# 1/sqrt on VectorE in eight instructions in place of eleven, in a graph network of two layers

## The chip, the cores and the metric

The kernel runs on one core of a Trainium2 chip. Its time is the device time of one execution in microseconds (us), the median of several. The engines in the profile are PE (TensorE, matrix products; PEld is its weight load), DVE (VectorE), ACT (ScalarE), POOL (GpSimd, which here does little but issue indirect DMAs: gathers and scatters of rows by an index) and SP (SyncE, which issues plain DMAs).

## The reference

There are 100,000 nodes with 64 features and 25,000 edges, sorted by destination. Each of two layers adds a message-passing term and normalises the rows.

```
edge_index = jnp.stack([src, dst])
x = _layernorm(x + _L0_gnn_ref(x, edge_index, edge_weight, edge_weight_n2, ...), axis=-1)
x = _layernorm(x + _L1_gnn_ref(x, edge_index, edge_attr_32, ...), axis=-1)
```

with `_layernorm(x) = (x - mean) / sqrt(var + 1e-5)`. The first layer computes Wh = x @ W + b, for every edge the cosine `dot / max(|Wr| |Wc|, 1e-8)` of the two end nodes' rows, and sums weighted rows over the edges of a node. The second puts both ends' rows and 32 edge features through two dense layers with silu, sums over the edges of a node, and puts the result and x through two more. So 1/sqrt is wanted for the variance of every row, twice, and for the product of two squared norms for every edge.

## The kernel before, in words

The 25,000 edges stand as 196 tiles of 128, in 49 groups of four tiles (G = 4). The 100,000 nodes stand as 98 chunks of 1,024 rows (R = 8 rows on each of 128 partitions). The program has these stages:

- Preparation: sorting the edges by source, weights, index tables (VectorE, to about 135 us). Meanwhile GpSimd gathers a row of x for every edge into a table, edge_rows.
- Early chunks: the first 24 chunks go through both layers as if a node had no edges (`early_steps`; the functions `dense_...` on each engine). SP stores the last pieces of edge_rows between the loads of these chunks.
- First pass (`body_a`, 49 groups and 4 more turns to empty the pipeline, written out in full by `straight`): in turn i GpSimd gathers two sets of four tiles for group i (`xg`, L449) and scatters the four tiles of group i - 4 (`prop_sums<-sm`, L453). VectorE computes the cosines and the running sums of the first layer. The other 74 chunks are woven in, six in four turns.
- Second pass (`body_b`, through `over_groups`, a loop with a step of four turns): the second layer for the nodes that have edges, in reverse order. In turn i GpSimd gathers four tiles (`xg<-prop_sums`, L449, after b_v of group i - 2) and scatters four of group i - 5 (`out_dram<-sm`, L457, after b_out). VectorE scans xt (L1287, a sum along the edges of a node, carried by `carry`), scans run (L1300), normalises rows of group i - 1 (`sqd`, which is the tile x1e, L1309), writes the output rows sm (L1312) and adds up the rows of group i (`wh`, L1317 and L1320, the latter after the gather of group i has landed).

All engines run their own instruction streams in the order written, and wait on semaphores. Every engine issues in order, so an instruction that waits holds up all behind it on that engine.

The root is `rsqrt_step(ch, k, n)`: step k of a chain over n columns, with the variances in rv, the root in ry and a work tile rw. In it v is rv, y is ry and w is rw. Each step waits for the one before (`ch.need(ch.root)`). Steps 0 and 1 make the guess from the bits (shift right by one, subtract from 0x5F3759DF), then come three Newton rounds of three steps (L1110, L1112, L1114). ROOT_STEPS is 11. Other work of VectorE is written between the steps: `dense_v` (vd, L1140), `dense_var1` and `dense_var2` (reductions into raw, L1146 and L1152), the reduction n2, and in `body_b` the two scans. The root is taken over 28 columns in the early chunks and the first pass, and over 12 in the second. B_STEPS is the number of semaphore counts that the loop of `body_b` adds in four turns: 4 x (1 + 11) = 48.

Of the kernel before, what the change touches and what calls it, by code (L numbers as in the profile page):

```python
# [5 lines left out]
I32 = mybir.dt.int32  # L6
BF16 = mybir.dt.bfloat16
ALU = mybir.AluOpType
# [23 lines left out]
def wait(eng, sem, value):  # L32

    if isinstance(value, int) and value <= 0:
        return
    eng.wait_ge(sem, value)
    eng.nop(nofuse=True)  # L37
# [1 line left out]

LAG, B_LAG = 5, 9  # L40

B_STEPS = 48


def over_groups(eng, groups, body, chain=None, per_pass=0, step=2, lag=LAG):
# [25 lines left out]
def gnn(nc, x, src, dst, edge_attr, edge_w, edge_w2, W, b, deg_coeff, coeff_param, scale_param,  # L71
# [42 lines left out]
    with ctx:  # L114
# [164 lines left out]
        def live(i):  # L279

            return not isinstance(i, int) or 0 <= i < GROUPS

        def alive(d):
            return not isinstance(d, int) or 0 <= d < CHUNKS
# [29 lines left out]
        def chunk_no(k, c, lag):  # L314

            return k * 6 + (EARLY + c - lag)
# [4 lines left out]
        def early_steps():  # L321
            return [(0, s - EARLY) for s in range(EARLY)]
# [583 lines left out]
        def _(dve):  # L906
            V = nc.vector
            TT, TS, STT, TTS = V.tensor_tensor, V.tensor_scalar, V.scalar_tensor_tensor, V.tensor_tensor_scan
# [180 lines left out]
            def r8(a):  # L1089
                return a[:, :].rearrange("p (r f) -> p r f", f=F)  # L1090
# [6 lines left out]
            def halves(a):  # L1097
                return a.rearrange("p g (h f) -> p (g h) f", f=F)

            def rsqrt_step(ch, k, n):  # L1100

                if k:
                    ch.need(ch.root)
                y, v, w = ry[:, 0:n], rv[:, 0:n], rw[:, 0:n]
                if k == 0:
                    ins = TS(w.bitcast(I32), v.bitcast(I32), 1, None, ALU.logical_shift_right)
                elif k == 1:
                    ins = TS(y.bitcast(I32), w.bitcast(I32), -1.0, float(0x5F3759DF), ALU.mult, ALU.add)  # L1108
                elif k % 3 == 2:
                    ins = TT(w, y, y, ALU.mult)  # L1110
                elif k % 3 == 0:
                    ins = STT(w, w, -0.5, v, ALU.mult, ALU.mult)  # L1112
                else:
                    ins = STT(y, w, 1.5, y, ALU.add, ALU.mult)  # L1114
                ch.root = ch.mark(ins)

            ROOT_STEPS = 11

            def variances(ch, cols):
                return ch.mark(TS(rv[:, cols], raw[:, cols], 1.0 / F, EPS_LN, ALU.mult, ALU.add))  # L1120
# [1 line left out]
            def dense_x1(k, c):  # L1122
                d = chunk_no(k, c, 2)
                if alive(d):
                    wait(dve, zd_set, d + 1)
                    wait(dve, vd_set, d - 1)
                    TT(r8(x1d[(EARLY + c) % 2]), r8(zd[(EARLY + c) % 2]), bc(ry[:, V1], F), ALU.mult).then_inc(x1d_set, 1)

            def dense_out(k, c):
                d = chunk_no(k, c, 5)  # L1130
                if alive(d):
                    wait(dve, od_out, d * 16)
                    TT(r8(od), r8(vd[(EARLY + c - 5) % 2]), bc(ry[:, V2], F), ALU.mult).then_inc(od_set, 1)

            def dense_v(k, c):
                d = chunk_no(k, c, 4)
                if alive(d):
                    wait(dve, od_ps, d + 1)
                    wait(dve, od_set, d - 1)
                    TT(vd[(EARLY + c) % 2][:, :], p_o[:, :], x1d[(EARLY + c) % 2][:, :], ALU.add).then_inc(vd_set, 1)  # L1140

            def dense_var1(k, c):
                d = chunk_no(k, c, 1)
                if alive(d):
                    wait(dve, sqd_set, d + 1)
                    V.tensor_reduce(raw[:, V1], r8(sqd), AXX, ALU.add).then_inc(var1_set, 1)  # L1146

            def dense_var2(k, c):
                d = chunk_no(k, c, 4)
                if alive(d):  # L1150
                    wait(dve, sqv_set, d + 1)
                    V.tensor_reduce(raw[:, V2], r8(sqv), AXX, ALU.add).then_inc(var2_set, 1)  # L1152
# [5 lines left out]
            def begin_roots(k, c):  # L1158
                wait(dve, var1_set, least(chunk_no(k, c, 2) + 1, CHUNKS))
                wait(dve, var2_set, least(chunk_no(k, c, 5) + 1, CHUNKS))  # L1160
                ch.need(variances(ch, slice(NE, NE + 2 * R)))

            for k, c in early_steps():
                if alive(chunk_no(k, c, 2)) or alive(chunk_no(k, c, 5)):
                    begin_roots(k, c)
                    for n in range(ROOT_STEPS):
                        rsqrt_step(ch, n, NE + 2 * R)
                        if n == 0:
                            dense_v(k, c)
                        if n == 6:  # L1170
                            dense_var1(k, c)
                        if n == 8:
                            dense_var2(k, c)
                    ch.need(ch.root)
                else:
                    dense_var1(k, c)
                    dense_var2(k, c)
                dense_x1(k, c)
                dense_out(k, c)

            def body_a(i, r, h, k):
# [5 lines left out]
                if roots:  # L1187
                    begin_roots(k, steps[0])
                    for n in range(ROOT_STEPS):
                        rsqrt_step(ch, n, NE + 2 * R)  # L1190
                        if n == 4:
                            dense_v(k, steps[0])
                    ch.need(ch.root)
                if old:
# [31 lines left out]
                if roots:  # L1226
                    for n in range(ROOT_STEPS):
                        rsqrt_step(ch, n, NE + 2 * R)
                        if n == 4:
                            dense_v(k, steps[1])  # L1230
                        if n == 8 and live(i):
                            V.tensor_reduce(n2[:, :, :].rearrange("p g h -> p (g h)"), halves(sq[:, :, :]), AXX, ALU.add)\
                                .then_inc(a_n2, 1)
                    ch.need(ch.root)
# [28 lines left out]
                if live(i):  # L1263
                    ch.need(t)

            straight(GROUPS, body_a, 4)
            dve.wait_ge(a_run, GROUPS)
            ch = Chain(dve, b_chain)

            def body_b(i, r, h, k):  # L1270
# [32 lines left out]
                if roots:  # L1303
                    for k in range(4, ROOT_STEPS):
                        rsqrt_step(ch, k, NE)
# [15 lines left out]

            over_groups(dve, GROUPS, body_b, ch, B_STEPS, step=4, lag=B_LAG)

# [26 lines left out]
```

## Time and profile before

| | us |
|---|---|
| median of 3 runs (lowest, highest) | 1644.87 (1643.56, 1649.91) |
| the profiled execution | 1644.58 |
| its span, first to last instruction | 1642.8 |
| VectorE busy | 1186.1 (72%) |
| GpSimd busy | 1184.2 (72%) |
| PE busy | 1123.3 (68%), mean granted clock 0.886 |

The span is what the trace covers; some 1.8 us of the execution's time lie around it. Busy shares are means over stages of different kinds, so the stages have to be read one by one: early chunks from about 135 to 290 us, the first pass to about 1067 us (its last scatter), the second pass to the end. In the timeline each line is an instruction with its start, its duration, its engine and its line in the program; the brackets hold the idle time of the engine ahead of it and what ended that.

### The profile page before, as it was taken

The page shows a single profiled execution, that of the slowest core. Times are in us where ns is not written, and L with a number is a line of the kernel's source. Part 1 is how long each engine was busy: PE and PEld are TensorE (multiplying, and loading weights), DVE is VectorE, ACT ScalarE, POOL GpSimd, SP SyncE. Part 2 cuts the span into 40 slices and gives each one's busy share as a digit, 9 for nine tenths or more (in the row PEclk, how much of TensorE's full clock was granted, in tenths as well). Part 3 has the DMA queues.
Part 4 walks back from the last instruction along what each step waited for, and adds up shares of the span by engine and source line. Part 5 has one row for each costly group of instructions (what it writes and reads, how often), then busy time and mean ns, then how long its engine had stood idle before and what let it go on. Part 6 is the DMA issues. An engine that isn't in the chain of part 4 may idle for free. (4 is left out here: it accounts for less than half of the span.)

```text
span 1642.8 us, 32043 instructions
## 1 busy us (share of the span) xinstructions
PE 1123.3 (68%) x6462; PEld 852.4 (52%) x6462; DVE 1186.1 (72%) x4072; ACT 739.6 (45%) x1573; POOL 1184.2 (72%) x1190
## 2 busy tenths in 40 slices
PE   0115667878778878777778777557777777777773
PEld 0103455666666666666667666334445444544541
DVE  7777777788777777777777777756666666666663
ACT  2003544565555555545545555334444444444441
POOL 7777775677777777777777777256777777777764
PEclk9999999999989989999989998768887888788786
DMA  8984444333333333333333333211111111111110
GB/s 181 357 339 134 138 139 130 90 94 100 91 86 91 96 85 93 94 86 88 98 86 88 88 92 85 62 42 32 37 36 34 34 35 35 33 35 36 34 24 12
DMA packets 130388, 146.74 MB, mean 89 GB/s; under 512 B 77396, under 2 KB 80097, under 8 KB 130118
## 3 DMA queue, kind: packets, MB, share of 16 engines
q1 hardware_dynamic: 78128, 77.98, 15.8%
q0 software_dynamic: 37632, 41.31, 11.7%
q10 hardware_dynamic: 14486, 25.90, 4.1%
q8 instruction: 48, 0.79, 0.2%
q14 instruction: 94, 0.77, 0.2%
HBM read 65.11 MB, written 80.48 MB: 89 GB/s over the span
## 5 line engine op out<-in xcount | busy, mean ns | idle before, releaser
L457 POOL DMA_INDIRECT out_dram<-sm,out_at x196 | 211.0, 1077 | 95.1 <-issue 59.4
L453 POOL DMA_INDIRECT prop_sums<-sm,sum_at x196 | 198.2, 1011 | 91.3 <-issue 53.6
L449 POOL DMA_INDIRECT xg<-edge_rows,edge_at x196 | 189.3, 966 | 72.6 <-issue 71.1
L449 POOL DMA_INDIRECT xg<-prop_sums,dst_at x196 | 190.9, 974 | 70.3 <-issue 59.5
L449 POOL DMA_INDIRECT xg<-in_x_dram,src_at x196 | 195.8, 999 | 60.2 <-issue 58.8
L449 POOL DMA_INDIRECT y_all<-in_x_dram,dst_i x196 | 192.6, 983 | 59.6 <-issue 59.6
L571 PE MATMUL p_t<-x1t,wt 128*128 128x512 f32 x196 | 110.6, 646 | 96.3 <-ACT x1t L765 96.3
L537 PEld LDWEIGHTS p_e<-z_w,xdt 128*128 128x128 f32 x784 | 121.6, 221 | 5.5
L537 PE MATMUL p_e<-z_w,xdt 128*128 128x128 f32 x784 | 121.1, 305 | 0.0
L756 ACT ACTIVATE sqd<-p_e 128x512 f32<-128x512 f32 x98 | 58.5, 597 | 138.8 <-PE p_e L537 117.1
L1112 DVE SCALAR_TENSOR_TENSOR rw<-rw,rv 128x28 f32<-128x28 f32 (+1 forms) x459 | 83.6, 182 | 40.3 <-DVE rw L1110 1.2
L1110 DVE TENSOR_TENSOR rw<-ry 128x28 f32<-128x28 f32 (+1 forms) x459 | 83.2, 181 | 40.3 <-DVE ry L1114 0.5
L1114 DVE SCALAR_TENSOR_TENSOR ry<-rw,ry 128x28 f32<-128x28 f32 (+1 forms) x459 | 82.0, 179 | 41.7 <-DVE rw L1112 1.8
L537 PEld LDWEIGHTS p_o<-n_w,hd 128*128 128x128 f32 x784 | 108.0, 199 | 3.7
L537 PE MATMUL p_o<-n_w,hd 128*128 128x128 f32 x784 | 108.5, 283 | 0.0
L681 PE MATMUL p_t<-ident,sqd 128*128 128x128 f32 x196 | 36.2, 315 | 104.4 <-DVE sqd L1309 104.4
L877 ACT ACTIVATE sq<-wh 128x512 f32<-128x512 f32 x49 | 30.9, 630 | 162.8 <-DVE wh L1320 162.8
L772 ACT ACTIVATE hd<-p_t,bn_col 128x512 f32<-128x512 f32 x98 | 67.0, 684 | 69.3 <-PE p_t L571 69.2
L571 PEld LDWEIGHTS p_t<-x1t,wt 128*128 128x128 f32 x196 | 30.6, 197 | 119.1 <-issue 119.1
L697 PE MATMUL p_z<-x1d,wt 128*128 128x512 f32 x98 | 90.9, 1028 | 0.0
L596 PE MATMUL p_t<-ident,xg 128*128 128x128 f32 x196 | 38.3, 330 | 66.6 <-DMA xg<-edge_rows,edge_at 66.6
L1248 DVE TENSOR_TENSOR_SCAN run<-links,run,p_x 64x512 f32<-64x512 f32 x48 | 61.0, 1271 | 30.0 <-ACT links L839 29.9
(241 smaller groups left out, 3160.2 us busy)
## 6 DMA issues: line engine op xcount, KB each, us to landing
prop_sums<-y_all SPq DMA_DIRECT2D x49, 512.0 KB
xd<-in_x_dram SPq DMA_DIRECT2D x98, 256.0 KB
out_dram<-od ACTq DMA_DIRECT2D x98, 256.0 KB
edge_rows<-y_all SPq DMA_DIRECT2D x14, 686.0 KB, 3.9
prop_sorted<-sm SPq DMA_DIRECT2D x49, 128.0 KB
xd<-prop_sorted SPq DMA_DIRECT2D x25, 128.0 KB
y_all<-in_x_dram,dst_i POOLq DMA_INDIRECT x196, 3.4
xg<-in_x_dram,src_at POOLq DMA_INDIRECT x196
```

Of the source, the lines that this page charges most:

```text
L449: nc.gpsimd.indirect_dma_start(to, None, table, bass.IndirectOffsetOnAxis(ap=index, axis=0))\
L453: nc.gpsimd.indirect_dma_start(table, bass.IndirectOffsetOnAxis(ap=index, axis=0), of, None)\
L457: nc.gpsimd.indirect_dma_start(table, bass.IndirectOffsetOnAxis(ap=index, axis=0), of, None, bounds_check=N - 1, oob_is_err=False).then_in ...
L537: last_mm = mm(p[:, s], left[:, s], right, start=False, stop=k == 3)
L571: mm(p_t[:, :], wt[:, 7, :], x1t[:, :], start=True, stop=True).then_inc(hd_ps, 1)
L697: mm(p_z[:, :], wt[:, 5, :], ht, start=True, stop=True).then_inc(b_m_ps, 1)
L756: A(sqd[:, :], p_e[:, :], ACT.Square).then_inc(sqd_set, 1)
L772: A(hd[:, :], p_t[:, :], ACT.Silu, bias=bn1_col[:, :]).then_inc(hd_set, 1)
L1110: ins = TT(w, y, y, ALU.mult)
L1112: ins = STT(w, w, -0.5, v, ALU.mult, ALU.mult)
L1114: ins = STT(y, w, 1.5, y, ALU.add, ALU.mult)
L1248: TTS(run[1 - q][:, :], links[:, :], p_x[0:F, :], 0.0 if isinstance(i, int) and i == 1 else run[q][:, G * P - 1:G * P], ALU.mult, ALU.add)\
```

## The change

The guess is made in one instruction: the bits of rv, read as an integer, times -0.5 plus 0x5F3759DF, written as the bits of ry. Then comes one step of higher order with fitted constants, four instructions (y*y, times v, a quadratic in that in two instructions, the last of which multiplies by y), and one Newton round with fitted constants, three instructions. ROOT_STEPS goes from 11 to 8 and B_STEPS from 48 to 4 x (1 + 8) = 36. The work written between the steps is put at earlier step numbers.

```diff
--- before.py
+++ after.py
@@ -39,7 +39,7 @@
 
 LAG, B_LAG = 5, 9
 
-B_STEPS = 48
+B_STEPS = 36
 
 
 def over_groups(eng, groups, body, chain=None, per_pass=0, step=2, lag=LAG):
@@ -1099,22 +1099,27 @@
 
             def rsqrt_step(ch, k, n):
 
+
                 if k:
                     ch.need(ch.root)
                 y, v, w = ry[:, 0:n], rv[:, 0:n], rw[:, 0:n]
                 if k == 0:
-                    ins = TS(w.bitcast(I32), v.bitcast(I32), 1, None, ALU.logical_shift_right)
-                elif k == 1:
-                    ins = TS(y.bitcast(I32), w.bitcast(I32), -1.0, float(0x5F3759DF), ALU.mult, ALU.add)
-                elif k % 3 == 2:
+                    ins = TS(y.bitcast(I32), v.bitcast(I32), -0.5, float(0x5F3759DF), ALU.mult, ALU.add)
+                elif k in (1, 5):
                     ins = TT(w, y, y, ALU.mult)
-                elif k % 3 == 0:
-                    ins = STT(w, w, -0.5, v, ALU.mult, ALU.mult)
+                elif k == 2:
+                    ins = TT(w, w, v, ALU.mult)
+                elif k == 3:
+                    ins = STT(w, w, -3.3344078063964844, w, ALU.add, ALU.mult)
+                elif k == 4:
+                    ins = STT(y, w, 4.997385501861572, y, ALU.add, ALU.mult)
+                elif k == 6:
+                    ins = STT(w, w, -0.02647693082690239, v, ALU.mult, ALU.mult)
                 else:
-                    ins = STT(y, w, 1.5, y, ALU.add, ALU.mult)
+                    ins = STT(y, w, 0.5632793307304382, y, ALU.add, ALU.mult)
                 ch.root = ch.mark(ins)
 
-            ROOT_STEPS = 11
+            ROOT_STEPS = 8
 
             def variances(ch, cols):
                 return ch.mark(TS(rv[:, cols], raw[:, cols], 1.0 / F, EPS_LN, ALU.mult, ALU.add))
@@ -1167,9 +1172,9 @@
                         rsqrt_step(ch, n, NE + 2 * R)
                         if n == 0:
                             dense_v(k, c)
+                        if n == 4:
+                            dense_var1(k, c)
                         if n == 6:
-                            dense_var1(k, c)
-                        if n == 8:
                             dense_var2(k, c)
                     ch.need(ch.root)
                 else:
@@ -1188,7 +1193,7 @@
                     begin_roots(k, steps[0])
                     for n in range(ROOT_STEPS):
                         rsqrt_step(ch, n, NE + 2 * R)
-                        if n == 4:
+                        if n == 2:
                             dense_v(k, steps[0])
                     ch.need(ch.root)
                 if old:
@@ -1226,9 +1231,9 @@
                 if roots:
                     for n in range(ROOT_STEPS):
                         rsqrt_step(ch, n, NE + 2 * R)
-                        if n == 4:
+                        if n == 2:
                             dense_v(k, steps[1])
-                        if n == 8 and live(i):
+                        if n == 5 and live(i):
                             V.tensor_reduce(n2[:, :, :].rearrange("p g h -> p (g h)"), halves(sq[:, :, :]), AXX, ALU.add)\
                                 .then_inc(a_n2, 1)
                     ch.need(ch.root)
```

The streams of PE, ScalarE and SP are the same as before. On VectorE 2919 rows become 2556. In a turn of the second pass VectorE has this behind its first scan (of xt), before (ry, rv and rw are the root's tiles, run is the second scan, sqd is x1e):

```order
L1110 TENSOR_TENSOR rw<-ry 128x12
L1294 COPY carry<-xt 64x1
L1112 SCALAR_TENSOR_TENSOR rw<-rw,rv 128x12
L1300 SCALAR_TENSOR_TENSOR run<-od,run,p_x 64x512
L1114 SCALAR_TENSOR_TENSOR ry<-rw,ry 128x12
L1110 TENSOR_TENSOR rw<-ry 128x12
L1112 SCALAR_TENSOR_TENSOR rw<-rw,rv 128x12
L1114 SCALAR_TENSOR_TENSOR ry<-rw,ry 128x12
L1110 TENSOR_TENSOR rw<-ry 128x12
L1112 SCALAR_TENSOR_TENSOR rw<-rw,rv 128x12
L1114 SCALAR_TENSOR_TENSOR ry<-rw,ry 128x12
L1309 TENSOR_TENSOR sqd<-wh,ry 128x512
```

and after:

```order
L1109 TENSOR_TENSOR rw<-ry 128x12
L1111 TENSOR_TENSOR rw<-rw,rv 128x12
L1299 COPY carry<-xt 64x1
L1113 SCALAR_TENSOR_TENSOR rw<-rw 128x12
L1305 SCALAR_TENSOR_TENSOR run<-od,run,p_x 64x512
L1115 SCALAR_TENSOR_TENSOR ry<-rw,ry 128x12
L1109 TENSOR_TENSOR rw<-ry 128x12
L1117 SCALAR_TENSOR_TENSOR rw<-rw,rv 128x12
L1119 SCALAR_TENSOR_TENSOR ry<-rw,ry 128x12
L1314 TENSOR_TENSOR sqd<-wh,ry 128x512
```

Ahead of the first scan there is one step of the root in both. Between the scans there are three steps and the copy of carry in both; the first of the three in the version before (L1108, ry from rw) stands just ahead of the first row shown. Behind the second scan there are four steps in place of seven, and then sqd.

In a turn of the first pass (the second root of a turn with two) VectorE has before:

```order
L1106 TENSOR_SCALAR rw<-rv 128x28
L1108 TENSOR_SCALAR ry<-rw 128x28
L1110 TENSOR_TENSOR rw<-ry 128x28
L1112 SCALAR_TENSOR_TENSOR rw<-rw,rv 128x28
L1114 SCALAR_TENSOR_TENSOR ry<-rw,ry 128x28
L1140 TENSOR_TENSOR vd<-p_o,x1d 128x512
L1110 TENSOR_TENSOR rw<-ry 128x28
L1112 SCALAR_TENSOR_TENSOR rw<-rw,rv 128x28
L1114 SCALAR_TENSOR_TENSOR ry<-rw,ry 128x28
L1110 TENSOR_TENSOR rw<-ry 128x28
L1232 TENSOR_REDUCE n<-sq 128x8
L1112 SCALAR_TENSOR_TENSOR rw<-rw,rv 128x28
```

and after:

```order
L1107 TENSOR_SCALAR ry<-rv 128x28
L1109 TENSOR_TENSOR rw<-ry 128x28
L1111 TENSOR_TENSOR rw<-rw,rv 128x28
L1145 TENSOR_TENSOR vd<-p_o,x1d 128x512
L1113 SCALAR_TENSOR_TENSOR rw<-rw 128x28
L1115 SCALAR_TENSOR_TENSOR ry<-rw,ry 128x28
L1109 TENSOR_TENSOR rw<-ry 128x28
L1237 TENSOR_REDUCE n<-sq 128x8
L1117 SCALAR_TENSOR_TENSOR rw<-rw,rv 128x28
L1119 SCALAR_TENSOR_TENSOR ry<-rw,ry 128x28
```

Here vd<-p_o,x1d comes behind the third step and not behind the fifth, and the reduction n<-sq behind the sixth of eight and not behind the ninth of eleven.

## Rows read from the trace of the kernel before

**Rows 1.** the page: busy time of each engine; the chain that ended last, by line
```profile
PE 1123.3 (68%) x6462; PEld 852.4 (52%) x6462; DVE 1186.1 (72%) x4072; ACT 739.6 (45%) x1573; POOL 1184.2 (72%) x1190
PE p_z L697 5%; PE p_o L691 3%; DVE sqd L1309 2%; PE p_t L681 2%; ACT x1d L896 2%; DVE ry L1114 2%; DVE rw L1110 2%; DVE rw L1112 1%; DVEq L26 1%; DVE ry L1108 0%; PE p_o L530 0%; PE p_d L685 0%; DVEq L37 0%; DVE wh L1320 0%; ACT sq L877 0%
```

**Rows 2.** GpSimd by line, 1120 to 1620 us: xcount, busy, mean ns, idle before
```profile
L457 POOL DMA_INDIRECT out_dram<-sm,out_at x185 | 200.1, 1082 | 81.8 <-issue 56.9 <-DVE sm L1312 24.8
```

**Rows 3.** by stretch: us, busy of PE, PEld, DVE, ACT, POOL (instructions), granted clock, DMA, GB/s
```profile
1114.80:1586.10 471.30, 351.94 (x1554) 233.76 (x1554) 319.86 (x903) 204.49 (x431) 353.27 (x345) 0.81 0.15 34
342.00:1027.30 685.30, 536.38 (x3597) 446.71 (x3598) 524.86 (x1982) 370.66 (x798) 524.44 (x528) 0.93 0.34 91
```

**Rows 4.** the timeline, 1343 to 1355 us: start us, us, engine, line, operation
```profile
1343.84 0.94 POOL L449 DMA_INDIRECT xg<-prop_sums,dst_at  x1 [0.30 <-issue]
...
1350.28 1.43 POOL L449 DMA_INDIRECT xg<-prop_sums,dst_at  x1 [0.30 <-issue]
...
1351.60 1.27 DVE L1300 TENSOR_TENSOR_SCAN run<-od,run,p_x 64x512 f32<-64x512 f32 x1
...
1352.02 0.97 POOL L449 DMA_INDIRECT xg<-prop_sums,dst_at  x1 [0.31 <-issue]
...
1352.80 0.14 DVE L1114 SCALAR_TENSOR_TENSOR ry<-rw,ry 128x12 f32<-128x12 f32 x1
...
1354.42 0.17 DVE L1114 SCALAR_TENSOR_TENSOR ry<-rw,ry 128x12 f32<-128x12 f32 x1
```

**Rows 5.** the timeline, where GpSimd waits longest, in brackets the idle time ahead
```profile
278.36 0.94 POOL L449 DMA_INDIRECT xg<-edge_rows,edge_at  x1 [13.16 <-issue]
...
331.81 0.99 POOL L453 DMA_INDIRECT prop_sums<-sm,sum_at  x1 [7.04 <-DVE sm L1261]
...
1038.68 0.96 POOL L453 DMA_INDIRECT prop_sums<-sm,sum_at  x1 [11.58 <-DVE sm L1261]
...
1114.82 1.02 POOL L457 DMA_INDIRECT out_dram<-sm,out_at  x1 [6.71 <-DVE sm L1312]
```

**Rows 6.** the chain at 1074 us, then the timeline at 1584 to 1596 us
```profile
1074.64 3.02 DMA xg<-prop_sums,dst_at
...
1584.82 0.94 POOL L449 DMA_INDIRECT xg<-prop_sums,dst_at  x1 [0.30 <-issue]
...
1595.75 0.41 DVE L1320 TENSOR_TENSOR wh<-xg,y_all 128x256 f32<-128x256 f32 x1
```

**Rows 7.** the timeline, VectorE's line and the GpSimd instruction started in it
```profile
306.75 0.68 DVE L1133 TENSOR_TENSOR od<-vd,ry 128x512 f32<-128x512 f32 x1
...
307.00 1.29 POOL L449 DMA_INDIRECT xg<-in_x_dram,src_at  x1 [0.30 <-issue]
...
1609.84 1.28 DVE L1287 TENSOR_TENSOR_SCAN xt<-links,carry,x1d 64x512 f32<-64x512 f32 x1 [1.14 <-ACT x1d L896]
...
1609.98 1.94 POOL L457 DMA_INDIRECT out_dram<-sm,out_at  x1 [0.30 <-issue]
```

**Rows 8.** the timeline, two steps of a root in the first pass, a wait
```profile
315.22 0.19 DVE L1112 SCALAR_TENSOR_TENSOR rw<-rw,rv 128x28 f32<-128x28 f32 x1
...
315.51 0.19 DVE L1114 SCALAR_TENSOR_TENSOR ry<-rw,ry 128x28 f32<-128x28 f32 x1
...
1047.12 1.27 DVE L1248 TENSOR_TENSOR_SCAN run<-links,run,p_x 64x512 f32<-64x512 f32 x1 [1.89 <-ACT links L839]
```

**Rows 9.** the timeline of the early chunks
```profile
234.78 0.69 DVE L1127 TENSOR_TENSOR x1d<-zd,ry 128x512 f32<-128x512 f32 x1 [0.24 <-DVE ry L1114]
...
241.32 0.69 DVE L1127 TENSOR_TENSOR x1d<-zd,ry 128x512 f32<-128x512 f32 x1 [0.24 <-DVE ry L1114]
...
244.04 0.60 PE L563 MATMUL p_x<-ident,x1d 128*128 128x128 f32 x4
```

**Rows 10.** the timeline at 1498 to 1502 us, VectorE
```profile
1498.78 0.41 DVE L1320 TENSOR_TENSOR wh<-xg,y_all 128x256 f32<-128x256 f32 x1
...
1501.92 1.29 DVE L1287 TENSOR_TENSOR_SCAN xt<-hd,carry,x1d 64x512 f32<-64x512 f32 x1
```

## The prediction

> **What bounds the kernel now.** I read the page first (busy time, chain), then the stretches of the timeline that the chain names, then GpSimd's own timeline from end to end, and last VectorE's against it. No engine is busy over 72%, and VectorE and GpSimd tie [rows 1]. For a reader the point is that GpSimd's 72% is a full engine in the middle of both passes: each of its indirect DMAs takes 0.94 to 1.02 us (0.975 on average where VectorE leaves it alone) and is followed by 0.30 us in which nothing is waited for [rows 2, 4]. So a slot costs about 1.28 us. An edge group of the first pass has 12 slots (15.3 us), one of the second pass has 8 (10.24 us). In the first pass GpSimd waits for VectorE only before its first scatter (7.04 us) and in the last three groups (11.58 us is the longest) [rows 5]; between them 528 instructions fill 685.3 us, 1.298 us each [rows 3]. In this middle VectorE has time to spare.
>
> The second pass is different. From GpSimd's first scatter (1114.8) to its last gather (1586.1) 344 slots take 471.3 us, 10.96 us a group and not 10.24 [rows 3, 5]. The 31 us above 344 x 1.28 = 440.3 are of two kinds. Busy time is 353.3, which is 16.9 over 345 x 0.975: pushes, below. The other 14 us are waits for VectorE's sm [rows 2]. Here the page's chain runs through VectorE, its steps on ry and rw, then PE's p_t, p_o and p_z, then ScalarE's x1d and back [rows 1]. The last gather of a group is issued 10.9 us before VectorE reads it, where the first group shows a landing after 3.02 us, 3.1 with the start of the read [rows 6]. So VectorE's loop sets the pace of the second pass, GpSimd runs some 7.8 us ahead and stands now and then at the scatter until sm is written.
>
> **The pushes.** When a GpSimd DMA starts while VectorE's scan xt<-...,carry,x1d runs, it ends 0.8 us after the scan's end: started 0.14 us into a 1.28 us scan it took 1.94 us in place of 0.98 [rows 7]. The scan that reads p_x from PSUM doesn't do this: a gather started 0.4 us into it took 0.97 [rows 4, 7]. In the first pass the same is done by od<-vd,ry, a 0.68 us tensor-tensor with both inputs in SBUF: a gather started 0.25 us into it took 1.29, and ended 0.86 us after it [rows 7]. The small steps of 0.17 us end too soon to matter.
>
> The Trainium skill ("SBUF — State Buffer", Who interferes with whom) says that a VectorE instruction with two SBUF inputs contends with a GpSimd instruction that reads SBUF, which these rows agree with; it also infers that tensor_tensor does not hold up descriptor generation, which the 1.29 us gather contradicts. By that second rule no push would be left to grow, and the sum would be the first rival below.
>
> **The change, part by part.** Three steps of eleven go in every call of the root. The new first step reads the bits of rv and writes ry, so rw<-rv goes; two later ones go with the third Newton round. The new steps are of the same shapes on the same tiles, so I price each at the old spacing. Start to start a step costs (1354.42 - 1352.80) / 6 = 0.27 us with 12 columns [rows 4] and 0.29 us with 28 [rows 8]. A call is shorter by 0.82 us in the second pass, by 0.87 us in the first. In the second pass all three go between the scan of p_x and sqd; ahead of the first scan there is one step as before, between the scans three and the copy as before. Nothing lies over these steps there, and PE waits for sqd: the loop gets the full 0.82 us. The moved pieces (vd after the third step and not the fifth, var1, var2 and n2 likewise) issue the same work, and no queue but VectorE's changes its order; I price the moves at 0, between -0.2 and +0.2 us a call, since an inserted 0.69 us instruction hides one 0.1 us gap between steps wherever it stands.
>
> Early chunks (24, up to about 290 us), 0 us. Their period of 6.54 us is a loop of PE and ScalarE. VectorE's x1d ends at 242.01 and PE takes it up at 244.04, 2.0 us later, since PE does p_o and p_e first [rows 9]. The last store of edge_rows is queued on SP behind these chunks' loads, and GpSimd stands 13.16 us for it [rows 5]. If that cover were not there, 24 x 0.87 = 21 us would be on offer, and at most those 13 could go; I keep that for the range.
>
> First pass. Middle: 0, GpSimd is full. VectorE's pieces shift against the slots, so the pushes change: over 1.298 - 1.28 = 0.018 us x 528 = 10 us are spent on them now, so I take 0 with -8 to +5. Filling: four calls lie between the first product of group 0 (about 293) and the sm that GpSimd waits 7.04 us for, 4 x 0.87 = 3.5 us, less what turns into waits for ScalarE, of which there are some already (one of 1.89 us in the last groups) [rows 8]. I take three of four, 2.6 us. Emptying, from the last gather to the last scatter: again four calls and the same kind of waits, 2.6 us (0 to 3.5). Together 5.2 us.
>
> Second pass. Filling, 4 calls up to the first scatter, all on the chain: 3.3 us. Emptying, 4 calls after the last gather's group: 3.3 us. Between them VectorE's loop, which sets the 10.96 us now, would fall to 10.96 - 0.82 = 10.14. That is less than GpSimd's 10.24 plus pushes, so GpSimd becomes the bound and its waits go. What is late next is the gather. The lead of 10.9 - 3.1 = 7.8 us is eaten, and it is a gain at the end: the last group is taken up 3.1 us after its gather and not 10.9 [rows 6]. What GpSimd gains in between depends on the pushes. With a slot grid of 1.28 us and a scan of 1.27, nearly always one start falls into the scan; at chance phases the mean push is 1.1 x 1.1 / 2 / 1.28 = 0.47 us. The lead lasts 7.8 / (10.24 + 0.47 - 10.14) = 14 groups. After that the scan hangs on the gather: 3.1 us to the read, 3.14 more to the scan when nothing else is late [rows 6, 10], together 6.24 us after the last gather's start, and the next group's first gather starts 6.44 us after it [rows 4]: 0.2 us into the scan, a push of 0.9 us. In periods in which PE stands at the half clock the scan comes later and misses that start. Bounds are 0 and 0.96 [rows 7]; I take 0.6 for the other 29 groups, nearer to the pushed row. Pushes: 14 x 0.47 + 29 x 0.6 = 24 of the 31 us, so 7 gained. The second pass gains 3.3 + 7.0 + 7.8 + 3.3 = 21.4 us.
>
> Sum: 5.2 + 21.4 = 26.6 us. The profiled execution took 1644.58 us with a span of 1642.8, 0.3 us under the median of 1644.87, so no correction: **1618 us**, 1.6% less.
>
> **Rivals.** (1) VectorE stays the bound of the second pass, because GpSimd gets in step with the faster loop and is pushed little. For it: a period near 8 slots makes a push of nothing possible. Against it: just under 10.24 us the grid slips back into the scan. Then all 52 calls count, 52 x 0.82 = 42.6, with 5.2 in the first pass: 1597 us. Should the early chunks shorten too, it is lower.
> (2) GpSimd takes back the gain: the push locks at 0.9 us. 14 x 0.47 + 29 x 0.9 = 32.7 us, 1.7 more than is lost there now; the second pass gains 3.3 - 1.7 + 7.8 + 3.3 = 12.7, the first 2.6, and 2 go in more pushes there: 1631 us. For it: the 6.24 against 6.44 us above. Against it: the granted clock of 0.81 delays PE's branch in some of the periods [rows 3].
> (3) Slower. The first pass has 6 chunks in 4 groups, and x1d and od, back to back, can each catch a slot. If every one of the 98 - 24 = 74 pairs pushed a slot by 0.45 us (a start as early in od as the 0.14 us of the scan row), that is 33 us against 10 now, 23 more. With (2) in the second pass: 1631 - 2 + 23 = 1652 us. It decides, with (2), from a mean push of about 0.35 us a pair on, where the other 15 us are used up. Against it: the pairs stand at six phases in a cycle.
> (4) No change within measurement: the pushes grow by what is saved, some 1640 us, between (2) and (3).
>
> **How the numbers follow.** My forecast 60%, (1) 15%, (2) 16%, (3) 3%, (4) 6%. The forecast's own range is 1609 to 1627. What this kernel's measurement tells from no change is 0.5%, 8.2 us. Under 1636.6 are the forecast, (1) and most of (2): 0.88. Within: 0.09. Slower: 0.03. The range takes in (2) and most of (1): 1600 to 1634.
>
> **What would show it.** Right: in the second pass GpSimd never waits for sm between 1120 and 1560 and VectorE waits at wh<-xg for a DMA in the later groups; scan-to-sqd falls from 5.14 to about 4.3 us; GpSimd's instructions under the scan stay at 1.2 to 1.9 us; from 340 to 1020 us GpSimd's slots stay at 1.30 us. Wrong: early chunks with a period under 6.5 us, GpSimd still waiting for sm in mid-pass, or GpSimd's mean time in the first pass above 1.02 us.

## The result, and the profile after

| | before | after |
|---|---|---|
| median of 5 runs each (lowest, highest), us | 1648.15 (1643.56, 1649.91) | 1618.91 (1616.4, 1620.72) |
| ratio after to before, 95% interval | | 0.9828 (0.9808 to 0.9848) |
| the profiled execution, us (span) | 1644.58 (1642.8) | 1620.72 (1618.9) |

The kernel is 1.7% faster; 1618 us was forecast. The two profiled executions lie 23.9 us apart and the medians 29.2, since the profile of before is of an execution near the fast end and that of after of the slowest of its five. The page of the version after, its busy times, and the chain that ended last by engine and by line, where [rows 1] had VectorE, PE and ScalarE:

```profile
PE 1119.0 (69%) x6462; PEld 850.9 (53%) x6462; DVE 1100.5 (68%) x3613; ACT 736.5 (45%) x1573; POOL 1191.6 (74%) x1190
...
POOL 18%; issue 12%; PE 1%; DVE 1%; ACT 0%; DMA 0%; POOLq 0%; DVEq 0%; ACTq 0%
...
POOL xg L449 10%; POOL out_dram L457 8%; DMA xg<-prop_sums,dst_at 0%; PE p_o L691 0%; POOLq L457 0%; PE p_w L663 0%; PE p_w L665 0%; PE p_e L670 0%; POOL prop_sums L453 0%; DVE sqd L1314 0%; PE p_z L697 0%; DVE wh L1325 0%; ACT sq L877 0%; DVE rw L1109 0%; DVE xt L1292 0%
```

VectorE has 85.6 us less to do, and the chain now runs along GpSimd's gathers and scatters. The two mid-passes of the version after, as in [rows 3] (us; busy of PE, PEld, DVE, ACT, POOL with instructions; granted clock; DMA share; GB/s). Here and below the first row goes from GpSimd's first scatter to its last gather of the first pass, the second likewise in the second pass, so a row holds 528 or 344 slots:

```profile
334.10:1023.50 689.40, 536.15 (x3610) 447.01 (x3610) 488.67 (x1788) 375.06 (x803) 528.53 (x528) 0.92 0.34 90
1116.90:1575.00 458.10, 346.28 (x1587) 229.35 (x1585) 303.25 (x791) 203.90 (x440) 353.21 (x344) 0.84 0.16 35
```

The 344 slots of the second pass take 458.1 us, where the version before has 471.2 for the same stretch. The 528 of the first take 689.4 against 685.1 (331.8 to 1016.9 in the version before): 4.3 us more, and GpSimd's busy time, 528.5 against 524.2, is where they are. Where GpSimd waited in [rows 5], now, and at the end of the gathers, as in [rows 6] (L1325 is the old L1320, L1317 the old L1312):

```profile
281.85 0.94 POOL L449 DMA_INDIRECT xg<-edge_rows,edge_at  x1 [14.67 <-issue]
...
334.14 0.99 POOL L453 DMA_INDIRECT prop_sums<-sm,sum_at  x1 [5.71 <-DVE sm L1266]
...
1116.98 1.02 POOL L457 DMA_INDIRECT out_dram<-sm,out_at  x1 [5.88 <-DVE sm L1317]
...
1573.76 0.94 POOL L449 DMA_INDIRECT xg<-prop_sums,dst_at  x1 [0.30 <-issue]
...
1576.33 0.46 DVE L1325 TENSOR_TENSOR wh<-xg,y_all 128x256 f32<-128x256 f32 x1 [1.74 <-DMA xg<-prop_sums,dst_at]
```

VectorE takes up the last group 2.6 us after its last gather's start, and not 10.9, and it waits 1.74 us for the DMA. One turn of the second pass, where [rows 4] had a gather of 1.43 us (L1292 is the scan of xt, L1314 sqd):

```profile
1402.42 0.69 DVE L1314 TENSOR_TENSOR sqd<-wh,ry 128x512 f32<-128x512 f32 x1 [0.17 <-DVE ry L1119]
...
1403.02 0.94 POOL L449 DMA_INDIRECT xg<-prop_sums,dst_at  x1 [0.31 <-issue]
...
1405.60 0.44 DVE L1325 TENSOR_TENSOR wh<-xg,y_all 128x256 f32<-128x256 f32 x1 [1.76 <-DMA xg<-prop_sums,dst_at]
...
1408.61 1.28 DVE L1292 TENSOR_TENSOR_SCAN xt<-od,carry,x1d 64x512 f32<-64x512 f32 x1
...
1409.47 1.22 POOL L449 DMA_INDIRECT xg<-prop_sums,dst_at  x1 [0.30 <-issue]
...
1413.11 0.69 DVE L1314 TENSOR_TENSOR sqd<-wh,ry 128x512 f32<-128x512 f32 x1 [0.17 <-DVE ry L1119]
```

Scan to sqd is 4.50 us in this turn and 4.31 in the median of all turns (5.14 before). VectorE stands 1.76 us for the gather that was started at 1403.02. The scan starts 5.59 us after that gather, and the next group's first gather 0.86 us into the scan: it takes 1.22 us, a push of 0.24. In six turns a gather starts early in the scan and is pushed by about 0.9 us:

```profile
1387.47 1.28 DVE L1292 TENSOR_TENSOR_SCAN xt<-x1t,carry,x1d 64x512 f32<-64x512 f32 x1 [0.56 <-ACT x1d L896]
...
1387.71 1.83 POOL L449 DMA_INDIRECT xg<-prop_sums,dst_at  x1 [0.30 <-issue]
```

GpSimd's waits for sm are gone between 1120 and 1560 us, and sqd comes every 10.7 us.

### The profile page after: what moved, and what is told of

Read it like the earlier page. It is cut to its first block and busy times, and to the rows that moved or that the text cites. A ratio compares the mean times of both kernels' runs of the same rounds, so it can differ in the third digit from the quotient of the medians.

```text
span 1618.9 us, 31005 instructions
## 1 busy us (share of the span) xinstructions
PE 1119.0 (69%) x6462; PEld 850.9 (53%) x6462; DVE 1100.5 (68%) x3613; ACT 736.5 (45%) x1573; POOL 1191.6 (74%) x1190
## 5 line engine op out<-in xcount | busy, mean ns | idle before, releaser
L453 POOL DMA_INDIRECT prop_sums<-sm,sum_at x196 | 203.2, 1037 | 88.8 <-issue 57.9
L449 POOL DMA_INDIRECT xg<-prop_sums,dst_at x196 | 203.1, 1036 | 65.4 <-issue 60.6
L457 POOL DMA_INDIRECT out_dram<-sm,out_at x196 | 198.4, 1012 | 69.7 <-issue 58.5
L1157 DVE TENSOR_REDUCE raw<-sqv 128x8 f32<-128x512 f32 x98 | 66.5, 679 | 56.9 <-ACT sqv L779 56.9
L1253 DVE TENSOR_TENSOR_SCAN run<-links,run,p_x 64x512 f32<-64x512 f32 x48 | 61.0, 1271 | 63.4 <-ACT links L839 63.4
L663 PE MATMUL p_w<-xt,wt 128*128 128x512 f32 x98 | 67.2, 775 | 33.6 <-ACT xt L892 31.6
L1145 DVE TENSOR_TENSOR vd<-p_o,x1d 128x512 f32<-128x512 f32 x98 | 67.8, 692 | 18.6 <-PE p_o L537 18.5
L546 PE MATMUL p_d<-ident,xd 128*128 128x128 f32 x392 | 66.9, 299 | 19.5 <-DVE n_w L1074 19.5
L665 PEld LDWEIGHTS p_w<-vd,wt 128*128 128x128 f32 x392 | 61.4, 223 | 32.2 <-issue 32.2
```

What stands on the lines that cost most here:

```text
L449: nc.gpsimd.indirect_dma_start(to, None, table, bass.IndirectOffsetOnAxis(ap=index, axis=0))\
L453: nc.gpsimd.indirect_dma_start(table, bass.IndirectOffsetOnAxis(ap=index, axis=0), of, None)\
L457: nc.gpsimd.indirect_dma_start(table, bass.IndirectOffsetOnAxis(ap=index, axis=0), of, None, bounds_check=N - 1, oob_is_err=False).then_in ...
L546: last_mm = tr(p_d[:, j * P:(j + 1) * P], xd[:, j * P:(j + 1) * P], ident[:, :])
L663: mm(p_w[:, :], wt[:, 0, :], xt[q][:, :], start=True, stop=False)
L665: last_mm = mm(p_w[:, j * P:(j + 1) * P], wt[:, 1 + j, :], eft, start=False, stop=j == G - 1)
```

## The experiments

Twelve runs. Each text names its theory 1, in most of them the prediction's account, and what speaks against it. The kernel before, timed beside these runs, took 1648.8 to 1650.9 us (medians).

| run | median us | ratio to before (95%) |
|---|---|---|
| before, again | 1648.92 | one execution, no interval |
| after, again | 1620.89 | 0.9839 (0.9806 to 0.9871) |
| eight steps in the second pass alone | 1615.37 | 0.9798 (0.977 to 0.9826) |
| eight steps in early chunks and first pass alone | 1657.34 | 1.0044 (1.0027 to 1.0062) |
| after, scan of xt from PSUM | 1610.4 | 0.978 (0.9735 to 0.9825) |
| before, scan of xt from PSUM | 1648.72 | 0.9998 (0.9976 to 1.002) |
| five steps everywhere | 1627.12 | 0.9879 (0.9836 to 0.9922) |
| eight in the second pass, scan from PSUM | 1607.98 | 0.9756 (0.9712 to 0.98) |
| after, first pass padded to eleven steps | 1614.43 | 0.9786 (0.9752 to 0.9821) |
| eight in the second pass, scan and sqd from PSUM | 1598.15 | 0.969 (0.9662 to 0.9717) |
| five in the second pass, scan and sqd from PSUM | 1596.14 | 0.9682 (0.9651 to 0.9713) |
| eleven in the first pass, pieces moved; eight in the second | 1614.62 | 0.9765 (0.9687 to 0.9844) |

**Which pass.** Four runs. The second profiles of both kernels have no edit; the other two keep two roots side by side (the comments are added here):

```diff
+            def rsqrt_second(ch, k, n):     # used by body_b, SECOND_STEPS = 8 (or 11)
...
+            def rsqrt_step(ch, k, n):       # used by the rest, ROOT_STEPS = 11 (or 8)
```

> The kernel before, unchanged, for a second profile of it. Between the profiles of before and after, GpSimd's first gather of edge_rows came 3.5 us later with the change (278.4 and 281.9 us), and its last scatter of the first pass 6.9 us later (1067.3 and 1074.2). Theory 1 (these are differences between executions, through TensorE's clock in the early chunks and through the pushes): this second profile of before lies apart from the first by as much, 2 to 7 us, at one of the two marks. Theory 2 (the shorter root itself delays the first pass): this profile gives 278 and 1067 again within 1 us.

> The changed kernel, unchanged, for a second profile of it and more times. Both theories: ratio 0.980 to 0.985. Theory 1 (differences between executions): its marks, 281.9 for the first gather of edge_rows and 1074.2 for the last scatter of the first pass, move by 2 to 7 us. Theory 2 (the change delays the first pass): they stay within 1 us. In both the second pass, from there to the last scatter, stays at 534 to 537 us.

> The root of eight instructions in the second pass alone; early chunks and first pass keep the eleven. Theory 1 (the gain lies in the second pass, where VectorE's loop set the pace until GpSimd does): all of the 29 us that the second pass lost between the profiles, less or more 3: ratio 0.980 to 0.985, some 1617 to 1624 us. Rival (the gain is of VectorE's time wherever it is spent): of the calls 52 are in the second pass, some 98 in the rest, so a third of the gain: ratio 0.993.

> The root of eight instructions in the early chunks and the first pass alone; the second pass keeps the eleven. Theory 1: GpSimd is full in the first pass and PE and ScalarE set the early chunks' period, so only filling and emptying can gain: my sum said 5.2 us, the two profiles say a loss of 6.9; so 1640 to 1655 us, ratio 0.997 to 1.003. Rival (the gain is of VectorE's time wherever it is spent): two thirds of the gain, ratio 0.989.

The mid-passes of the four, in this order:

```profile
332.30:1017.00 684.70, 539.29 (x3610) 448.73 (x3610) 526.80 (x1989) 373.23 (x803) 523.81 (x528) 0.92 0.35 91
1115.90:1591.00 475.10, 353.43 (x1552) 236.25 (x1550) 319.31 (x903) 204.62 (x431) 355.45 (x344) 0.81 0.16 34
```

```profile
331.40:1021.00 689.60, 534.93 (x3610) 446.88 (x3610) 490.17 (x1790) 374.86 (x803) 528.65 (x528) 0.92 0.34 90
1114.30:1573.90 459.60, 347.51 (x1587) 230.31 (x1585) 303.33 (x791) 203.61 (x440) 354.81 (x344) 0.84 0.16 35
```

```profile
332.60:1017.00 684.40, 535.59 (x3610) 445.79 (x3610) 526.82 (x1989) 373.12 (x803) 523.47 (x528) 0.93 0.35 91
1110.40:1565.80 455.40, 343.55 (x1584) 226.75 (x1584) 302.56 (x791) 203.17 (x440) 350.77 (x344) 0.85 0.16 36
```

```profile
333.80:1022.20 688.40, 537.16 (x3610) 448.57 (x3610) 490.65 (x1788) 374.97 (x803) 527.44 (x528) 0.92 0.34 91
1120.50:1597.50 477.00, 354.00 (x1553) 237.64 (x1552) 319.60 (x904) 205.71 (x433) 354.82 (x344) 0.81 0.16 34
```

Mid first pass is 684.4 to 685.1 us in the three profiles with eleven steps there and 688.4 to 689.6 in the three with eight. The profiles with the same root there lie within 1.2 us of each other, so theory 2 holds for this stretch: the shorter root costs the middle of the first pass 3 to 5 us. For the start of the first gather of edge_rows theory 1 holds: 278.4 and 279.1 with eleven steps, 281.9, 278.9 and 281.6 with eight, and in the runs below with eleven 280.0 to 282.4; that mark moves by 3 us whatever the root. The rivals' ratios, 0.993 and 0.989, are refuted by 0.9798 and 1.0044: the whole gain comes of the shorter root in the second pass. Both runs fell just outside theory 1's ranges as well (0.980 to 0.985, and 0.997 to 1.003), because the shorter root in the early chunks and the first pass costs 0.4% of the kernel's time, where I had allowed for nothing on the whole. Only part of that lies in the first pass. From the start of its first gather to that of its last scatter the second pass, with the same eight steps, takes 533.6 and 534.9 us in the two profiles with eight steps in the first pass, and 530.0 to 530.8 in three with eleven there (the padded and the moved one, further down, among them); GpSimd is busy 353.2 and 354.8 us in the one case and 349.8 to 351.6 in the other, so it is pushed more. How the first pass carries over into the second isn't shown.

**What a push is.** The silu in front of the scan writes to PSUM (mt is the tile it writes), and the scan reads it there. PE, which writes p_z next, now waits until the scan has read it (b_agg, raised by the scan). Three runs:

```diff
-        mt = x1d[1][0:F, :]
+        mt = p_z[0:F, :]
...
-                    wait(pe, b_m, i - 2)
+                    wait(pe, b_agg, i - 2)
                     mm(p_z[:, :], wt[:, 5, :], ht, start=True, stop=True).then_inc(b_m_ps, 1)
```

> The changed kernel, with the silu output that the scan of xt reads left in PSUM (written over p_z) and not in SBUF, so that the scan has one SBUF input. Theory 1 (GpSimd's slots bound the second pass, and a scan with two SBUF inputs pushes them): no GpSimd instruction started under this scan takes over 1.05 us, pushes in mid-pass fall from 16 to 18 us to under 5, and from the first gather of the second pass to its last scatter it takes 522 to 527 us in place of 534 to 535 (it can't be under 522, where VectorE's loop binds): ratio to before 0.974 to 0.979. Rival (the long GpSimd instructions come from the DMA queue or from PE, the scan only stands beside them): pushes and time as in the changed kernel, 0.982 to 0.985.

> The kernel before, with the same edit alone (the scan of xt reads PSUM). Theory 1 (in the kernel before VectorE's loop sets the pace of the second pass): the pushes under the scan go, GpSimd waits for sm by as much more, and the time stays: ratio 0.997 to 1.002. Rival (pushes cost time whenever they are there): 17 to 19 us less, ratio 0.989.

> Eight steps in the second pass alone, and the scan of xt from PSUM. Theory 1: the gains add up, 35 us of the second pass's root and 8 to 12 of the scan: 1603 to 1610 us beside a kernel before of 1650, ratio 0.971 to 0.976, below all others here. Rival (the scan's pushes are no cause): as the eight steps in the second pass alone, 0.980.

The second pass of the version after with the scan from PSUM, then of the version before with it:

```profile
1115.80:1566.00 450.20, 340.41 (x1578) 225.03 (x1577) 302.04 (x790) 202.27 (x440) 345.43 (x344) 0.85 0.16 36
```

```profile
1117.40:1591.40 474.00, 351.96 (x1546) 234.99 (x1545) 319.76 (x903) 203.01 (x430) 344.41 (x344) 0.81 0.15 34
```

In the version before GpSimd's busy time falls by 9 to 11 us (344.4 against 353.2 and 355.4) and the stretch stays (474.0 against 471.2 and 475.1): the pushes lay in time for which GpSimd would have waited anyway. That VectorE's loop was the bound is shown by this, and the rival's 0.989 is out. After the change the same edit takes 8 to 9 us off the stretch, and from its first gather to its last scatter the second pass takes 524.5 us, inside the 522 to 527. The third run's 0.9756 is at the upper end of theory 1's range, with an interval that reaches 0.980; its second pass takes 523.4 us against 530.0 with the scan in SBUF. My figure "pushes under 5 us" missed: 7.9 us of excess were left, nearly all in instructions started under sqd, the next VectorE instruction with two SBUF inputs.

**How much more VectorE time is worth.** The Newton round is left out as well (`ROOT_STEPS = 5`), and the pieces written behind steps 5 and 6 move behind step 4.

> The changed kernel without its Newton round: five steps per root in place of eight, so the roots are left coarser. Three more steps go from every call, as many as the change took. Theory 1 (GpSimd is the bound now): in the second pass only filling (3.3 us) and emptying (3.3 us) gain, the rest is a longer wait of VectorE for the gather; the first pass moves by its pushes alone, between -4 and +6 us; ratio to before 0.976 to 0.984. Rival (VectorE's time is the measure): a second gain like the first, 25 to 30 us, ratio 0.966 to 0.968.

```profile
334.30:1024.10 689.80, 540.82 (x3610) 451.94 (x3610) 451.04 (x1587) 375.01 (x803) 528.90 (x528) 0.91 0.34 90
1111.10:1579.70 468.60, 335.91 (x1585) 216.52 (x1585) 280.68 (x659) 201.42 (x440) 363.81 (x344) 0.87 0.16 35
```

Three steps less gained nothing over eight: 1627 against 1621 us, with intervals that overlap (the profile is of the fastest of four executions; its span is 1621.2 us, against 1617.5 and 1618.9 with eight). The rival, a second gain like the first, is out. VectorE isn't the bound: in the turn below it waits 2.79 us for a gather. But GpSimd is busy 363.8 us in 344 slots, 9 to 11 more than with eight. One turn shows why: both the scan (L1292) and sqd (L1314) now catch a gather.

```profile
1398.77 1.28 DVE L1292 TENSOR_TENSOR_SCAN xt<-hd,carry,x1d 64x512 f32<-64x512 f32 x1
...
1399.54 1.30 POOL L449 DMA_INDIRECT xg<-prop_sums,dst_at  x1 [0.31 <-issue]
...
1402.24 0.69 DVE L1314 TENSOR_TENSOR sqd<-wh,ry 128x512 f32<-128x512 f32 x1 [0.17 <-DVE ry L1115]
...
1402.42 1.33 POOL L449 DMA_INDIRECT xg<-prop_sums,dst_at  x1 [0.30 <-issue]
...
1406.68 0.42 DVE L1325 TENSOR_TENSOR wh<-xg,y_all 128x256 f32<-128x256 f32 x1 [2.79 <-DMA xg<-prop_sums,dst_at]
```

That GpSimd is the bound holds; the gain that theory 1 expected, 0.976 to 0.984, did not come (0.9879): a faster VectorE moves its two-input instructions against the slots, and this cost more than filling and emptying gained (36.0 us in place of 40.9, and 33.5 in place of 36.0).

**Without pushes.** The last step of the second pass's root is written as two instructions, for sqd into free columns of p_o, for sm into ry:

```diff
-                    ins = STT(y, w, 0.5632793307304382, y, ALU.add, ALU.mult)
+                    ch.mark(STT(p_o[:, RY:RY + 2 * G], w[:, 0:2 * G], 0.5632793307304382, y[:, 0:2 * G], ALU.add, ALU.mult))
+                    ins = STT(y[:, 2 * G:n], w[:, 2 * G:n], 0.5632793307304382, y[:, 2 * G:n], ALU.add, ALU.mult)
...
-                    TT(halves(x1e), halves(wh[:, :, :]), bc(ry[:, 0:2 * G], F), ALU.mult).then_inc(b_x1, 1)
+                    TT(halves(x1e), halves(wh[:, :, :]), bc(p_o[:, RY:RY + 2 * G], F), ALU.mult).then_inc(b_x1, 1)
```

> Eight steps in the second pass alone, the scan of xt from PSUM, and the root that sqd reads left in PSUM as well (the last step is written as two instructions, one for PSUM and one for SBUF), so that sqd has one SBUF input too. Theory 1: the pushes under sqd, 6 to 8 us in the kernel without this, fall under 2; but VectorE's loop (10.14 us and about 0.1 for the added instruction) is now as long as GpSimd's eight slots (10.24), so little is left to gain: the second pass takes 520 to 526 us, ratio 0.972 to 0.978. Rival (pushes cost their length whatever VectorE does): 6 us less than with the scan alone, ratio 0.971.

> As the one with scan and sqd reading PSUM, but with five steps in the second pass in place of eight (coarser roots there; the first pass keeps eleven steps). With five steps and the SBUF inputs the second pass took 536.8 us and its mid-pass 467.3, with pushes of 26.5 us. Theory 1 (bare slots are the floor): without pushes mid-pass takes 440 to 445 us and the second pass 508 to 516, ratio 0.965 to 0.970. Rival (five steps are slow for another reason, such as the clock or the DMA queue): mid-pass stays above 455 us.

Mid second pass with eight steps, then with five:

```profile
1110.80:1552.90 442.10, 311.03 (x1585) 204.03 (x1584) 305.59 (x835) 201.88 (x440) 336.82 (x344) 0.92 0.17 37
```

```profile
1110.40:1552.00 441.60, 343.83 (x1591) 223.72 (x1589) 282.94 (x703) 200.08 (x440) 336.78 (x344) 0.85 0.17 37
```

And two VectorE instructions of the first of the two with the gathers started in them (L1313 is the scan, L1335 sqd):

```profile
1403.22 1.27 DVE L1313 TENSOR_TENSOR_SCAN xt<-links,carry,p_z 64x512 f32<-64x512 f32 x1
...
1404.11 0.99 POOL L450 DMA_INDIRECT xg<-prop_sums,dst_at  x1 [0.30 <-issue]
...
1407.58 0.69 DVE L1335 TENSOR_TENSOR sqd<-wh,p_o 128x512 f32<-128x512 f32 x1 [0.17 <-DVE ry L1140]
...
1407.93 0.94 POOL L450 DMA_INDIRECT xg<-prop_sums,dst_at  x1 [0.30 <-issue]
```

A gather started 0.89 us into the scan takes 0.99 us, one started in sqd 0.94, and of the 344 slots none is over 1.02. They take 442.1 and 441.6 us with either number of steps: this is the bare slot, 1.285 us, and the floor of this pass. Five steps fit theory 1 (mid-pass 441.6, the second pass 511.7 us, ratio 0.968). The kernel with eight steps is the fastest of those that compute the whole, 3.1% under the kernel before. My expectation for it (520 to 526 us for the second pass, ratio 0.972 to 0.978) failed: from the start of the first gather to that of the last scatter (1587.2) it is 514.8, and the ratio is 0.969. The rival named with it, that pushes cost their length whatever VectorE does, said 0.971, which the interval holds. VectorE's loop is not the bound here, since VectorE waits for a gather in every turn from 1246 us on, 1.4 to 1.6 us in nearly all of them:

```profile
1410.53 0.42 DVE L1346 TENSOR_TENSOR wh<-xg,y_all 128x256 f32<-128x256 f32 x1 [1.53 <-DMA xg<-prop_sums,dst_at]
```

So the 10.14 us that I had for VectorE's loop, 10.96 - 0.82, were too many. Why is open. The clock is not the reason: over the whole kernel this profiled execution had a granted clock of 0.918, the three others of the same kernel had 0.893 to 0.899, and all four took 1597.9 to 1598.2 us.

**The first pass's 4 us.** The last root step is followed by three idle steps; in a second kernel the old eleven steps stand with the moved pieces:

```diff
+                else:                       # k = 8, 9, 10
+                    ins = TT(w, y, v, ALU.mult)
```

> The changed kernel with three idle steps (a product of ry and rv into rw, read by nobody) after the eighth of every root of the early chunks and the first pass; the inserted pieces stay at the places of the changed kernel. It leaves the lengths of before and the arithmetic and places of after. Theory 1 (the first pass loses 4 to 5 us because VectorE's x1d and od move against GpSimd's slots when the root is shorter): the 528 slots of mid first pass take 682.5 to 684 us as with eleven steps, ratio as eight steps in the second pass alone, 0.977 to 0.982. Rival (the kinds of steps or the moved pieces cost it): 687 to 689 us, as in the changed kernel, ratio 0.983.

> Eleven old steps in the early chunks and the first pass, but with vd, var1, var2 and n2 at the places of the changed kernel (behind steps 3 and 6 and not 5 and 9); eight steps in the second pass. It differs from the eight steps in the second pass alone by the moves only. Mid first pass took 683 to 684 us with the old steps and places, 687 to 688 with the new, 685.0 with new steps padded to eleven and new places. Theory 1a (the moves cost the 1 to 2 us between 683.5 and 685.0, the shorter length the rest): 684.5 to 685.5 us. Theory 1b (the moves cost nothing, the padding didn't restore the lengths exactly): 682.5 to 684 us. Time in both: ratio 0.976 to 0.982.

```profile
334.10:1020.30 686.20, 538.66 (x3610) 448.55 (x3610) 526.30 (x1991) 375.44 (x803) 525.35 (x528) 0.93 0.35 91
```

```profile
333.10:1015.50 682.40, 536.34 (x3610) 446.29 (x3610) 528.93 (x1992) 375.45 (x803) 521.55 (x528) 0.93 0.34 91
```

686.2 us with padding, 682.4 with eleven steps and the pieces moved, against 684.4 to 685.1 before and 688.4 to 689.6 after (the expectations counted these stretches 1.2 us shorter, to the last gather's start). Neither theory's numbers came out: the moves alone gain 2 us, and the padding takes back only part of the loss. But stretch less busy time is 160.8 to 161.0 us in all of them: only the pushes differ. The traces say under which instruction. Over the 0.95 us of a gather and 1.0 of a scatter, GpSimd's instructions started under x1d took 4.3 to 5.5 us in all in the three profiles with the old root and places, and 7.7 to 9.4 in the three with the new; for those started under od it is 9.6 to 10.8 and 9.9 to 11.0. So what the shorter root costs there are pushes under x1d. With padding it is 4.7 and 11.8, with the pieces moved 4.3 and 8.7. Which placement is best isn't derived, only tried at four points, and the last two were profiled once each.

## Why the prediction was right

- **GpSimd full in the middle of the first pass, no gain there:** right, shown by the run with eight steps in the first pass alone. The pushes rose by 4.3 us, inside the -8 to +5 that I kept, for which my sum had 0.
- **Filling the first pass, 2.6 us:** 1.1 (53.4 to 52.3 us from the first gather of edge_rows to the first scatter). **Emptying it, 2.6 us:** nothing; last gather to the end of the last scatter is 51.6 before, 51.9 after, and 51.7 with eight steps in the second pass alone. Here are the two stretches, before and after:

```profile
1015.70:1067.30 51.60, 30.53 (x161) 22.91 (x161) 37.18 (x129) 18.00 (x35) 20.70 (x21) 0.77 0.21 61
...
1022.30:1074.20 51.90, 32.82 (x161) 23.91 (x161) 34.34 (x115) 18.04 (x36) 22.12 (x21) 0.70 0.23 65
```

GpSimd's three waits for sm there fell from 25.7 to 24.6 us, and its busy time rose from 20.7 to 22.1, in pushes. Part of what the shorter calls saved turned into waits of VectorE: its scan's waits for ScalarE's links grew from 3.3 to 4.5 us in this stretch, and over the whole first pass from 30.0 us to 63.4:

```profile
L1253 DVE TENSOR_TENSOR_SCAN run<-links,run,p_x 64x512 f32<-64x512 f32 x48 | 61.0, 1271 | 63.4 <-ACT links L839 63.4
```

- **Early chunks, 0:** right. The period is 6.53 us, as before. The first gather of edge_rows came 3.5 us later in the profile of after, a mark that moves by as much with the same root, as shown above.
- **Filling the second pass, 3.3 us:** 3.1 (44.0 to 40.9). **Lead eaten and emptying, 7.8 + 3.3 = 11.1 us:** 12.8 from the last gather's start to the last scatter's (48.8 to 36.0). Right, with the wait on the DMA that was named as its sign.
- **Mid second pass, 7 us:** 13.1. The mechanism held (VectorE-bound, then GpSimd-bound with VectorE hanging on the gather); the term that was off is the pushes. The sum put 24 us on them; against the 336.8 us of the kernel without pushes GpSimd is busy 16.4 us longer, as much as before (353.2 us in both), so that all of its waits for sm came off the stretch. I put 3.1 us from a gather's start to its read, from the first group of the pass, and so a start 0.2 us into the scan and 0.9 us of push, and took 0.6. The read comes 2.6 us after, the start 0.74 to 0.87 us into the scan in most of the later turns, and those pushes are 0.2 to 0.4; six in the pass are about 0.9.
- **Scan to sqd, about 4.3 us:** 4.31 in the median.
- That the total came out is luck in part: two errors cancel. By the profiles the second pass gained 29.1 us in place of 21.4, and what lies ahead of it lost 5.2 in place of gaining 5.2, which makes the 23.9 us between the two profiled executions and not 26.6. The nearness of 1618 to 1618.91 owes something to the medians too: that of before was 1644.87 of three executions when the forecast was made and is 1648.15 of five, so the measured gain is 29.2 us for 26.6 forecast.

## What to carry to other kernels

When two engines tie, find which waits for which in each stage, and how far ahead the other one runs: the lead is a gain that comes once. Where GpSimd issues indirect DMAs, count its slots, and keep long VectorE instructions from reading two inputs in SBUF: leaving one in PSUM, for the scan and for sqd, was worth 1.1% here beyond the root, and for the scan nothing at all as long as VectorE was the bound. Make the cheaper root only where VectorE is late.

## What the runs showed of the hardware

An indirect DMA on GpSimd that starts while VectorE runs an instruction with two inputs in SBUF is held by it: it then ends 0.75 to 0.90 us after that instruction, so that a start in its last 0.2 us or so costs nothing. That went for the scan of xt and for tensor_tensor (sqd, x1d, od). How long VectorE's instruction has to be under way depends on the kind: under the scan, starts up to 0.09 us into it were not held (0.94 to 0.98 us) and from 0.11 us on they were; under sqd and x1d the border lies between 0.04 and 0.05 us; under od, which mostly follows another instruction with two inputs in SBUF (x1d, or the 0.22 us sc<-dot,cs), 22 of the 25 starts up to 0.03 us into it took about 1.5 us too, over all the profiles. With one of the two inputs in PSUM there was no hold: 344 slots in 442 us, the longest instruction 1.02 us. The Trainium skill ("SBUF — State Buffer", Who interferes with whom) has the lock for two SBUF inputs, which these runs agree with; it also infers that tensor_tensor does not hold up the writing of descriptors, and with that they disagree: the gather of 1.33 us under sqd is one of many.

The granted clock in mid second pass was 0.92 in the profiled execution of the kernel with eight steps and no pushes, and 0.84 to 0.85 in the others with eight steps there, with PE busy 311 us in place of 340 to 348. This belongs to that execution and not to the kernel, as the clocks of its three other executions show, and it changed nothing in the time. Why it was granted is open.
